# Spike count as five comparisons with constants, three feed-forward buffers, ScalarE squares and alternating banks in the last group

### Which function is being tuned?

```python
x = _layernorm(x + self_attention(x))            # 16 heads of 64
x = _layernorm(x + cross_attention(x, ctx))      # 16 heads of 16, 4 kv heads, time bias
h = jnp.square(jax.nn.relu(jnp.einsum('bsd,fd->bsf', x, W_fc)))      # 256 -> 1024
y = jnp.einsum('bsf,df->bsd', h, W_proj)                             # 1024 -> 256
def step(mem, _):                                # BETA 0.9, THRESHOLD 1.0, 5 steps, mem0 = 0
    reset = spike_fn(mem - THRESHOLD)            # spike_fn(u) = (u > 0)
    mem_new = BETA * mem + y - reset * THRESHOLD
    return (mem_new, spike_fn(mem_new - THRESHOLD))
x = _layernorm(x + jnp.sum(spikes, axis=0) / 5)
```

### What was edited?

The membrane steps are replaced by five comparisons of y with constants that are computed on the host (the smallest y that fires at least 1, 2, ... 5 times), whose results are added. The last group reads y for them out of PSUM, with no copy. The relu goes into its own tile of two buffers; h, h_hi and h_lo have three buffers; h_hi is taken by ScalarE as a square of the relu. In the last group ScalarE makes the square for h_sb too (elsewhere VectorE), and odd units use bank_qk in place of bank_hc. The order of turns is altered to match.

```diff
+LEVELS = spike_levels()      # bisection on the host, five constants
 
+        ACT_SQUARES = range((GROUPS - 1) * FT, GROUPS * FT)
+        def h_bank(k):
+            return QK if k in ACT_SQUARES and k % 2 else HC
+        def squared(k):
+            first = ACT_SQUARES.start
+            return (h_square_act, k - first + 1) if k in ACT_SQUARES else (h_square, k + 1)
 
 # TensorE
-                use_bank("HC", h_relu, k + 1)
-                product3(HC[:, H_COLS], [lambda c: wfc_hi[:, f, c, :], lambda c: wfc_lo[:, f, c, :]],
+                use_bank("HC" if h_bank(k) is HC else "QK", h_relu, k + 1)
+                product3(h_bank(k)[:, H_COLS], [lambda c: wfc_hi[:, f, c, :], lambda c: wfc_lo[:, f, c, :]],
-                turn(ffn_down, n, 23)
+                turn(ffn_down, n, 24)
 
 # ScalarE
             def relu(k):
                 act.wait_ge(h_mm, k + 1)
-                act.wait_ge(h_ready, past(k - 1))
-                act.activation(h_sb[:, k % 2, :], HC[:, H_COLS], ACT.Relu).then_inc(h_relu, 1)
+                if k >= 2:
+                    act.wait_ge(*squared(k - 2))
+                act.activation(relu_sb[:, k % 2, :], h_bank(k)[:, H_COLS], ACT.Relu).then_inc(h_relu, 1)
 
             def hidden_part(k):
-                act.wait_ge(h_square, k + 1)
-                act.wait_ge(y_mm, past(k - 1))
-                act.copy(h_hi[:, k % 2, :], h_sb[:, k % 2, :]).then_inc(h_part, 1)
+                act.wait_ge(h_relu, k + 1)
+                act.wait_ge(y_mm, past(k - H_BUFS + 1))
+                act.activation(h_hi[:, k % H_BUFS, :], relu_sb[:, k % 2, :], ACT.Square).then_inc(h_part, 1)
+                if k in ACT_SQUARES:
+                    act.wait_ge(h_ready, past(k - H_BUFS + 1))
+                    act.activation(h_sb[:, k % H_BUFS, :], relu_sb[:, k % 2, :], ACT.Square).then_inc(h_square_act, 1)
 
             def y_copy(g):
+                if g == GROUPS - 1:
+                    return
...
-                turn(y_copy, n, 30, STEPS)
-                turn(hidden_part, n, 22)
+                turn(y_copy, n, 31, STEPS)
...
                 turn(relu, n, 21)
-                turn(rsqrt_guess, n, 35, STEPS, 2)
+                turn(hidden_part, n, 21)
+                turn(rsqrt_guess, n, 36, STEPS, 2)
 
 # VectorE
             def square(k):
+                if k in ACT_SQUARES:
+                    return
                 dve.wait_ge(h_relu, k + 1)
-                dve.tensor_tensor(h_sb[:, k % 2, :], h_sb[:, k % 2, :], h_sb[:, k % 2, :], ALU.mult)\
+                dve.wait_ge(h_ready, past(k - H_BUFS + 1))
+                dve.tensor_tensor(h_sb[:, k % H_BUFS, :], relu_sb[:, k % 2, :], relu_sb[:, k % 2, :], ALU.mult)\
                    .then_inc(h_square, 1)
 
-            spike_first, spike_charge (x4), spike_reset (x4), spike_count (x4): 13 operations a group
+            def spike_level(g, i):
+                last_group = g == GROUPS - 1
+                y = Y2.rearrange("p (b d) -> p b d", b=G) if last_group else y_sb
+                if i == 0:
...
+                    dve.tensor_scalar(count[:, :, :], y[:, :, :], LEVELS[i], None, ALU.is_gt).then_inc(counted, 1)
+                    return
+                dve.wait_ge(counted, SPIKE_STEPS * g + i)
+                dve.scalar_tensor_tensor(count[:, :, :], y[:, :, :], LEVELS[i], count[:, :, :], ALU.is_gt, ALU.add)\
+                   .then_inc(counted, 1)
 
             def residual_spikes(g):
                 dve.wait_ge(counted, SPIKE_STEPS * (g + 1))
-                dve.scalar_tensor_tensor(mem[:, :, :], count[:, :, :], 1.0 / SPIKE_STEPS, x2[:, g % 2], ALU.mult,
+                dve.wait_ge(out_stored, 16 * g)
+                dve.scalar_tensor_tensor(result[:, :, :], count[:, :, :], 1.0 / SPIKE_STEPS, x2[:, g % 2], ALU.mult,
                                          ALU.add).then_inc(added[2], 1)
```

More of the change, by code:

```diff
@@ L39 @@
 FT = FF // P
+H_BUFS = 3
 VU = H * HD // D
 STEPS = 8
-SPIKE_STEPS, BETA = 5, 0.9
-LATER_STEPS = SPIKE_STEPS - 1
+SPIKE_STEPS, BETA, THRESHOLD = 5, 0.9, 1.0
 EPS = 1e-5
@@ L49 @@
 N = GROUPS * STEPS
-ALL_STEPS = 61
+ALL_STEPS = 62
 WARM_UP, WARM_GAP = 12, 8
@@ L57, with spikes, spike_levels @@
 PIECES_FIRST = 3
+def spikes(y):
+    y, beta, threshold = np.float32(y), np.float32(BETA), np.float32(THRESHOLD)
+    mem, fired = np.float32(0), 0
+    for _ in range(SPIKE_STEPS):
+        reset = np.float32(mem > threshold)
+        mem = beta * mem + y - reset * threshold
+        fired += bool(mem > threshold)
+    return fired
+def spike_levels():
+    levels = []
+    for fired in range(1, SPIKE_STEPS + 1):
+        low, high = np.float32(0), np.float32(2 * THRESHOLD)
+        assert spikes(low) < fired <= spikes(high)
+        while np.nextafter(low, high) < high:
+            middle = np.float32((np.float64(low) + np.float64(high)) / 2)
+            low, high = (middle, high) if spikes(middle) < fired else (low, middle)
+        levels.append(float(low))
+    return levels
+LEVELS = spike_levels()
 def past(value):
@@ L141, in decoder_layer @@
         x2T_hi, x2T_lo = sb("x2T_hi", [DC, T], F32R), sb("x2T_lo", [DC, T], F32R)
-        h_sb = sb("h_sb", [2, T])
-        h_hi, h_lo = sb("h_hi", [2, T], F32R), sb("h_lo", [2, T], F32R)
-        y_sb, charge, mem, count = (sb(n, [G, D]) for n in ("y_sb", "charge", "mem", "count"))
+        relu_sb = sb("relu_sb", [2, T])
+        h_sb = sb("h_sb", [H_BUFS, T])
+        h_hi, h_lo = sb("h_hi", [H_BUFS, T], F32R), sb("h_lo", [H_BUFS, T], F32R)
+        y_sb, count, result = (sb(n, [G, D]) for n in ("y_sb", "count", "result"))
+        raw_late = sb("raw_late", [G, D])
         bn, mv = sb("bn", [3, G, 6]), sb("mv", [3, G, 2])
@@ L172, in decoder_layer @@
         h_mm, h_relu, h_square, h_part, h_ready = (sem("h_" + n) for n in ("mm", "relu", "square", "part", "ready"))
+        h_square_act = sem("h_square_act")
         y_mm, y_evac, out_ready = sem("y_mm"), sem("y_evac"), sem("out_ready")
-        charged, reset, counted = sem("charged"), sem("reset"), sem("counted")
+        counted = sem("counted")
         added, ln_step, var_ready, log_taken, guess_ready = (
@@ L199, in decoder_layer @@
         EARLY += [o2T.rearrange("p b j q -> p (b j q)"), flat(x1T[:])]
-        LATER = [flat(t) for t in (y_sb[:], charge[:], mem[:], count[:], h_sb[:], x2[:, 0], x2[:, 1])]
+        LATER = [flat(t) for t in (y_sb[:], raw_late[:], result[:], count[:], h_sb[:, 0:2], x2[:, 0], x2[:, 1])]
         RAW = EARLY + LATER
@@ L287, in result_out @@
                 sp.wait_ge(out_ready, g + 1)
-                sp.dma_start(out[g], mem[:, :, :]).then_inc(out_stored, 16)
+                sp.dma_start(out[g], result[:, :, :]).then_inc(out_stored, 16)
             for g in range(GROUPS):
@@ L523, in ffn_down @@
                     last = add_product3(Y2[:, b * D:(b + 1) * D],
-                                        [h[:, k % 2, b * P:(b + 1) * P] for h in (h_hi, h_lo)],
+                                        [h[:, k % H_BUFS, b * P:(b + 1) * P] for h in (h_hi, h_lo)],
                                         [wpj_hi[:, f, :], wpj_lo[:, f, :]], f == 0 and b == 0, f == FT - 1)
@@ L761, in norm_result @@
             def norm_result(g):
-                norm(2, g, mem, mem).then_inc(out_ready, 1)
+                norm(2, g, result, result).then_inc(out_ready, 1)
             def maxima_self(i):
@@ L855, in square @@
             def square(k):
+                if k in ACT_SQUARES:
+                    return
                 dve.wait_ge(h_relu, k + 1)
-                dve.tensor_tensor(h_sb[:, k % 2, :], h_sb[:, k % 2, :], h_sb[:, k % 2, :], ALU.mult)\
+                dve.wait_ge(h_ready, past(k - H_BUFS + 1))
+                dve.tensor_tensor(h_sb[:, k % H_BUFS, :], relu_sb[:, k % 2, :], relu_sb[:, k % 2, :], ALU.mult)\
                    .then_inc(h_square, 1)
-            def spike_first(g):
-                dve.wait_ge(y_evac, g + 1)
-                dve.tensor_scalar(count[:, :, :], y_sb[:, :, :], 1.0, None, ALU.is_gt).then_inc(counted, 1)
@@ L866, in spike_charge @@
[L866 to L885, removed]
+            def spike_level(g, i):
+                last_group = g == GROUPS - 1
+                y = Y2.rearrange("p (b d) -> p b d", b=G) if last_group else y_sb
+                if i == 0:
+                    if last_group:
+                        dve.wait_ge(y_mm, FT * (g + 1))
+                    else:
+                        dve.wait_ge(y_evac, g + 1)
+                    dve.tensor_scalar(count[:, :, :], y[:, :, :], LEVELS[i], None, ALU.is_gt).then_inc(counted, 1)
+                    return
+                dve.wait_ge(counted, SPIKE_STEPS * g + i)
+                dve.scalar_tensor_tensor(count[:, :, :], y[:, :, :], LEVELS[i], count[:, :, :], ALU.is_gt, ALU.add)\
@@ L889, in residual_spikes @@
                 dve.wait_ge(counted, SPIKE_STEPS * (g + 1))
-                dve.scalar_tensor_tensor(mem[:, :, :], count[:, :, :], 1.0 / SPIKE_STEPS, x2[:, g % 2], ALU.mult,
```

(33 more changed lines are left out.)

### Where does the old version spend its time?

The page is one execution under the profiler, slowest core; times in us unless marked ns, Lnnn a source line. Parts: engine busy times, 40 slices in busy tenths (PEclk is TensorE's granted clock), DMA queues, the critical chain, the costliest instruction groups (busy, mean ns, idle before and its releaser), DMA issues.

```text
span 324.5 us, 6947 instructions; the slowest of 8 cores (318.5 to 324.5 us)
## 1 busy us (share of the span) xinstructions
PE 282.8 (87%) x2360; PEld 240.9 (74%) x2360; DVE 201.2 (62%) x665; ACT 211.7 (65%) x810; POOL 93.3 (29%) x113
## 2 busy tenths in 40 slices
PE   8699989788999999999999999999889898857500
PEld 8598978577887867888897888897767766746400
DVE  2346566564354654644437347358879699959776
ACT  3468786387798777869866776697667787332300
POOL 1032151013135203114432322243504355323300
PEclk9899999799999999999999999999999999999965
DMA  6998530300000020000001000000000000000000
GB/s 110 226 204 282 210 96 20 98 2 0 2 2 13 8 97 2 1 2 2 1 19 65 2 2 1 0 3 2 1 2 12 23 0 3 32 0 3 32 0 32
DMA packets 8962, 13.10 MB, mean 40 GB/s; under 512 B 1888, under 2 KB 3424, under 8 KB 8928
## 3 DMA queue, kind: packets, MB, share of 16 engines
q1 hardware_dynamic: 8928, 12.67, 14.2%
HBM read 11.61 MB, written 1.05 MB: 39 GB/s over the span
## 4 chain that ended last, share of the span: by engine, by line
PE 62%; DVE 20%; issue 7%; ACT 4%; DMA 3%; POOL 2%; SPq 1%; POOLq 0%; DVEq 0%; ACTq 0%
PE bank_qk L310 15%; PE bank_y L315 10%; PE bank_scores L374 6%; PE bank_hc L384 5%; PE bank_scores L315 4%; PE bank_hc L310 4%; DVE p_sb L832 3%; PE bank_y L310 3%; PE bank_pt L468 3%; PE bank_qk L444 3%; DVE charge L871 3%; DMA pT<-in_weights 3%; DVE mem L879 2%; DVE bn L729 1%; PE bank_pv L485 1%
## 5 line engine op out<-in xcount | busy, mean ns | idle before, releaser
L640 ACT ACTIVATE p_sb<-p_sb,negmax 128x128 f32<-128x128 f32 x128 | 49.6, 391 | 8.7 <-DVE negmax L832 8.7
L979 POOL TENSOR_TENSOR h_lo<-h_sb,h_hi 128x256 fp32r<-128x256 f32 x32 | 25.4, 795 | 102.9 <-ACT h_hi L669 102.9
L948 POOL TENSOR_TENSOR vn<-v_sb,rsum 128x256 f32<-128x256 f32 x32 | 22.7, 710 | 107.7 <-DVE rsum L773 103.2
L590 ACT ACTIVATE e_sb<-bank_scores,negmax 128x128 f32<-128x128 f32 x128 | 45.5, 373 | 3.2 <-DVE negmax L767 3.1
L832 DVE CUSTOM_DVE_ANT_0 p_sb<-bank_scores,tbias 128x128 f32<-128x128 f32 x128 | 29.4, 285 | 24.5 <-PE bank_scores L315 20.5
L972 POOL TENSOR_TENSOR p_sb<-p_sb,rsum 128x512 f32<-128x512 f32 x32 | 34.3, 1072 | 3.4 <-DVE rsum L840 2.3
L767 DVE TENSOR_REDUCE negmax<-bank_scores 128x4 f32<-128x512 f32 x32 | 22.0, 688 | 12.0 <-PE bank_scores L374 11.7
L374 PE MATMUL bank_scores<-q_sb,k_sb 64*128 64x128 f32 x256 | 23.1, 299 | 5.4 <-ACT k_sb L581 3.6
L315 PE MATMUL bank_y<-wpj_hi,h_lo 128*128 128x256 f32 x64 | 21.0, 327 | 7.4 <-POOL h_lo L979 7.4
L590 ACT ACTIVATION_READ_ACCUMULATOR e_sb<-bank_scores,negmax 128x1 f32 x128 | 26.9, 210 | 0.0
L310 PE MATMUL bank_qk<-x_hi,wqk_lo 128*128 128x256 f32 x112 | 25.0, 304 | 1.6 <-DVE q_lo L822 1.0
(11 more groups left out here) (168 smaller groups left out, 802.7 us busy)
## 6 DMA issues: line engine op xcount, KB each, us to landing
pT<-in_weights SPq DMA_DIRECT2D x5, 256.0 KB, 6.8
x_raw<-in_xT SPq DMA_DIRECT2D x4, 256.0 KB, 4.6
c_raw<-in_cT SPq DMA_DIRECT2D x4, 256.0 KB, 3.0
x<-in_weights SPq DMA_DIRECT2D x4, 256.0 KB, 5.5
x_res<-in_x SPq DMA_DIRECT2D x4, 256.0 KB, 2.8
out<-mem SPq DMA_DIRECT2D x4, 256.0 KB, 2.0
y_sb<-in_weights SPq DMA_DIRECT2D x3, 256.0 KB, 7.2
vb_sb<-in_v_b SPq DMA_DIRECT2D x4, 128.0 KB, 9.4
```

Of the source, the lines that this page charges most:

```text
L590: last = act.activation(e_sb[:, i % 2, hh, b, :], SS[:, hh, b * P:(b + 1) * P], ACT.Exp, bias=negmax1[:, i % 2, n:n + 1], accum_out=sums1[ ...
L640: last = act.activation(p_sb[:, j % 2, h, :], p_sb[:, j % 2, h, :], ACT.Exp, scale=-1.0, bias=negmax2[:, j % 2, h:h + 1], accum_out=sums2[ ...
L948: pool.tensor_tensor(vn[:, i % 2, :, :].rearrange("p b (h d) -> p b h d", h=2), v_sb[:, i // 2 % 2, :, i % 2 * P:(i % 2 + 1) * P].rearrang ...
L979: pool.tensor_tensor(h_lo[:, k % 2, :], h_sb[:, k % 2, :], h_hi[:, k % 2, :].bitcast(F32), ALU.subtract)\
```

### What were the times without the change?

| what | us |
|---|---|
| median of 3 runs (lowest, highest) | 327.41 (326.69, 328.52) |
| the profiled execution, its own time | 327.0 |
| span of its slowest core (the 8 cores: 318.5 to 324.5) | 324.5 |
| busy: PE, ACT, DVE, POOL | 282.8, 211.7, 201.2, 93.3 |

### What was expected?

The prediction took TensorE as the bound until about 287.8 us and chains between engines behind that. Tail, last feed-forward and groups ahead summed as 327.4 - 5.5 - 6.9 - 0.7 = 314.3 us, range 310.8 to 317.8 us.

### Faster or slower?

The edit saved 4.1% of the run time.

The changed kernel takes 313.98 us (median of four runs, 312.65 to 315.63), against 327.69 us for the kernel before in the same series: a ratio of 0.9585 (95% interval 0.9532 to 0.9639), 13.7 us less.

A forecast was written before the change was run, and what follows sets the result against it.

The forecast's parts named there:

- The tail: From the copy of y to the last group's residual: five dependent operations for thirteen and no copy give 5.5 us.
- The last group's feed-forward: From 287.8 to 309.1 us: three buffers, two banks and no VectorE in the chain let units overlap, giving 6.9 us.
- The groups ahead: Before the last feed-forward, with VectorE nearly full: eight operations fewer a group may give TensorE another 0.7 us.
- The way to a slower end: First three groups' feed-forward: ScalarE waits for each turn's up-product, stalling copies; 14.4 us, about 329.4 us; chance of slower 0.03.

### Why the prediction came out right, and which of its terms did not

**What the time came from.** The main cause of the 13.7 us is that VectorE has five operations for the spikes of a group where it had thirteen. With the comparisons alone, in a kernel that is otherwise the one before, the time was 316.34 us, so 11.4 of the 13.7 us (ratio 0.9647, 95% interval 0.9605 to 0.9689, where the whole change has 0.9585, 0.9532 to 0.9639). With buffers, banks and ScalarE squares alone, and the thirteen operations kept, it was 326.88 us (ratio 0.9975, 0.9943 to 1.0008): nothing that can be measured. The second part of the change is worth 2.4 us by the medians once the first is there. The two intervals overlap, but the mean span of the eight cores, over the executions that the ratios count, agrees: 310.8 us with the comparisons alone, 308.6 with the whole change.

**The tail: right.** The forecast was that the stretch from y to the residual loses 5.5 us, five dependent operations at 0.72 us and no copy. Measured on the mean core: 9.2 to 3.7 us, 5.5 us.

**The last group's feed-forward: its size was off, and what the gain depends on was left out.** The forecast was 6.9 us, from buffers, banks and the square's move to ScalarE together; measured are 5.5 us, from 21.5 to 16.0.

- The missing 1.4 us are TensorE's clock. The changed kernel's granted clock falls to 0.50, the lower of its two levels, 1.2 GHz, for about 3.5 us of the last feed-forward, on all eight cores of the profiled execution; in the kernel before one core of eight shows it and seven keep 1.00. TensorE stood still for 0.9 us ahead of the transposes of x2 and for 1.9 us behind them before it started on the products. With seven matmuls, whose results nothing uses, placed in the 1.9 us the clock held on all cores and the feed-forward took 14.6 us. Before, it took 21.3 us on the seven cores whose clock held, so at full clock the gain is 6.7 us, near the forecast, which took the clock as full without saying so. The page "TensorE: Matmul & The Clock Gate" of the Trainium skill, section "What's actually happening", says that the gate follows how busy the engine has lately been. The traces agree: filling the 1.9 us was enough to hold the clock on all eight cores.
- 0.5 us of those 1.9 us are new. The norm of group 1's result now stands in VectorE's queue ahead of the lo part of x2, which starts 1.84 us after the start of the transposes and not 1.3. The prediction did not look at what the later turns put there. With the norm moved behind it, it was 1.31 us again and the clock held on seven cores of eight.
- The overlap does shorten this stretch without the comparisons (16.0 us), but then moves the wait: with the thirteen operations kept in all groups, 13.8 us stand between the last product and the residual, against 9.2 before. With the thirteen put back into the changed kernel in group 2 alone, that stretch to the residual is 7.6 us against 3.7, and the kernel takes 318.20 us. Group 2's spikes start about 5.6 us into the last group's feed-forward, and with thirteen operations they, the residual and the norm take 15 us more (290.55 to 305.5 us on core 3 of that run), so they end 4 us behind the last product. The forecast took VectorE to be out of the chain there, and it is so only because the comparisons are short.
- In turn the comparisons alone shorten the feed-forward to 18.5 us (18.1 where the clock held). The eight squares of the last group waited 6.0 us for VectorE before and 0.8 us then.
- Which of the three parts of the overlap (third buffer, second bank, squares on ScalarE) earns how much was not measured.

**The groups ahead: too small.** The forecast gave 0.7 us for VectorE's relief before the last feed-forward. On the mean core it starts 2.3 us earlier, and that is after the new half microsecond was paid. The stretch from the first group's transposes of x2 to the last group's, which is free of the scatter at the start, went from 147.6 to 144.5 us on the six cores whose clock held in it: 3.1 us. With the thirteen operations put back in the first two groups alone it is 146.9 us again, and the kernel takes 316.83 us, 2.9 us more. With the comparisons alone it was 143.9 us. So the comparisons are worth 2.4 to 3.7 us there, by what stands beside them. The row that bore on it had been read: VectorE 10.9 of 11 us busy. Its 0.7 us was not worked out from any wait. The wait to look at was TensorE's for the normed weights of the cross-attention: 2.1 us on every core before, none on any core after, and 1.9 us on every core with the thirteen put back in the first two groups.

**The total.** 314.3 us were forecast and 313.98 us measured. The nearness is partly luck: 1.4 us too much in the feed-forward and 1.6 us too little ahead of it cancel. It also sums parts that do not stand alone: the 5.5 us of the overlap shorten the kernel only with the comparisons.

**The way to a slower end, stalls of ScalarE by the new order of its turns, came only in small.** The forecast priced them at 0.6 us in each of the 24 turns of the first three groups' feed-forward, 14.4 us in all (its 329.4 us leaves the 0.7 us ahead out of the gains). Those turns lie between the first group's transposes of x2 and the last group's. With overlap and order changed and the thirteen operations kept, that stretch is 146.9 us on seven cores, 0.7 us shorter than before. With the comparisons in place, the overlap and the order make it 0.6 us longer, 144.5 us against 143.9 with the comparisons alone. A new wait of TensorE goes with it, for ScalarE's copy of the transposed weights of the cross-attention (pT), from 235 to 286 us (us in total, times, longest):

```profile
PE bank_pv L526 <- ACT pT L688: 1.1, 2, 0.8
```

It is the same on all eight cores of the changed kernel and of the run with the overlap alone, and there is none on any core before or with the comparisons alone. That relu in its new place causes it is not shown.

### What carries over to other kernels?

Price an operation count on a full helper engine in three places: in the tail, in the chains that queue behind it, and in the groups ahead where another engine waits for its small results; here they were about 5, 3 and 2.4 to 3.7 us. When a stage is made to overlap, look at what is to run beside it on the engine that was taken out of its chain: overlap without relief of VectorE moved 4.6 of 5.5 us from one stage to the next and gained nothing measurable. And after a change of order, look at TensorE's idle time just before a dense stage: where the wait was half a microsecond longer, the clock fell on all eight cores, against one of eight with the shorter wait, and cost 1.2 to 1.5 us of the stage behind it.

### What did the runs show of the hardware?

**The clock can fall after TensorE has become busy again.** On core 5 of the changed kernel the idle stretches ended at 285.6 us at full clock; matmuls of 256 columns then started 0.21 us apart from about 286.5 to 289.7 us, and 0.12 us apart behind that. The page "TensorE: Matmul & The Clock Gate" of the Trainium skill, section "Back-to-back issue gap", gives for single matmuls at 1.2 GHz an interval of their columns divided by the clock; for 256 columns that comes to an estimated 0.21 us, and the trace agrees. On other cores the fall began earlier or later: over the 31 falls near the last group's first up-product it came between 1.0 us before that product and 1.5 us behind it. The program does not fix the outcome alone. With 1.4 us of idle time between the transposes and the first product the clock fell on 5 of 24 cores (1 of 8 before, 3 of 8 with the comparisons alone, 1 of 8 with the norm later); with 1.9 us it fell on 26 of 32 (8 of 8 in the changed kernel, 6 with the overlap alone, 5 and 7 with the membrane in groups 0 and 1 and in group 2). What makes cores with the same idle time differ stays open.

**VectorE and GpSimd stretch each other, and the one that starts second pays.** The first numbers are of all eight cores of the changed kernel with the thirteen membrane operations put back in group 2, from 270 us on. A 128x512 VectorE operation there with two inputs in SBUF takes 0.67 to 0.69 us when GpSimd is idle at its start, also where a lo part starts beside it later. When GpSimd is already busy it takes 1.11 us in the median, and up to 1.22. The lo part takes 0.72 to 0.74 us alone and up to 1.3 us beside such operations. On core 3 the membrane operation that starts at 296.36 us keeps its 0.68 us, and the lo part that starts at 296.48 us takes 1.16. With the thirteen kept in all groups beside the new overlap, the thirteen operations take 11.2 us beside the last feed-forward (core 0); in the tail of the kernel before they take 8.5. The page "SBUF — State Buffer" of the Trainium skill, section "SBUF: two separate sides", says that a VectorE operation with two SBUF inputs and a GpSimd operation that reads SBUF share one pair of ports, which the one that starts first holds for its whole length. The traces agree. No run here took one of the two away to show it by itself.
